# Two expert tiles ahead of the plan: part of the expert work placed between the last routing steps of a gated cross-attention and mixture-of-experts layer

## The chip, the cores and the metric

The kernel runs on one core of a Trainium2 chip. The metric is the device time of one execution in microseconds. Five engines run their own instruction streams, in order, and meet in semaphores: TensorE (PE, matmuls and transposes), VectorE (DVE), ScalarE (ACT), GpSimd (POOL) and SyncE (SP, which here only issues DMAs). ACT and POOL issue DMAs too; POOL issues the indirect ones, which scatter rows to addresses held in a tile.

## The reference, cut to what matters

8 batches of 256 tokens, width 256. First a cross-attention with 16 heads to 120 keys per batch, then a mixture of 8 experts with two experts chosen per token.

```python
x = x + tanh(g_xattn) * attention(layernorm(x), ctx, ctx, mask)   # tanh(logits) * C, softmax, @ W_out.T
xn = layernorm(x)
top_w, top_idx = top_k(xn @ W_gate, 2)            # 8 experts
top_w = softmax(top_w)
for e in range(8):
    h = gelu(xn @ W_in[e] + b_in[e])              # 256 -> 1024
    y = h @ W_out[e] + b_out[e]                   # 1024 -> 256
    out += combine[..., e] * y                    # zero for tokens that did not choose e
x = x + tanh(g_ffn) * out
```

## The kernel before, in words

**First half, batches.** A loop over batches is written out by hand, engine by engine, as a software pipeline: `step(b)` on each engine holds work of several batches. On ACT it is the tanh of half the heads of batch b (`bounded`, L443), copies of batch b-2's transposed rows (`xn2_turned`, L467), batch b-1's attention values (`keep_values`, L436) and batch b+1's queries (`queries`, L428), then the exponentials (`weigh`, L453) and a small exponential of the gap between the two best gate values (`choice`, L461). On PE it is the scores of b (L887), the transposes (L862), the spreading of the inverse sums (`spread`, L925), the gate of b-2 (L957), the projection of b-1 (L935), the values of b (L905, L914) and the rank of b-2 (L968, L969). DVE normalises, splits float32 operands into a high and a low float32r half (`split_keys`, `low_query` L565), multiplies the attention values (`attend`), chooses the two experts (`choose`), adds the residual (L584) and works out each row's slot (`slots`, L629 to L651). POOL computes reciprocal roots as a power (`rstd`, L321, L323) and sends each batch's rows to `slot_rows` in DRAM with four indirect DMAs (`send`, L338). In SP's queue stand the loads, a pad at each expert's second tile (L263) and each batch's x rows to `out` (L267).

**Slots.** In `slot_rows` each expert has a region of `CAP` rows. The slot of a row is the expert's running base plus its rank within the batch, so an expert's rows are dense from the region's start. When all batches are ranked, `plan` holds per expert the first tile number, the end, the last row and the count of tiles of 256 rows (at least 2). A pad of zero-weight rows is written behind the last row of each expert (`end_with_pad`, L229).

**Second half, tiles.** For each tile SP reads 256 rows into `xs` (L279), PE turns them (`turn_slots`), DVE splits them (`turned`, L780, L782), PE does the first product in three float32r parts (L1026, 48 matmuls), ACT two Gelus per block (L516: one to a float32r high part, one in full), DVE the low part (`low`, L811), PE the second product (L1039 with the high part, L1045 with the low), DVE weighs the rows (L840) and POOL adds them to `out` with two indirect DMAs (L398). Beside it DVE splits the next expert's weights, half of each matrix per tile. PE runs a device loop over pairs of experts, and in it a loop over each expert's tiles. Between the halves PE waits for all ranks and all sends (L1049 to L1051) and issues some matmuls of the identity (`keep_busy`, L997).

Memory of the second half (`w_in_sb1`, `w_out_sb1`, `xs`, `hid` and others) lies over tiles of the first (`probs`, `keys_raw`, `keys`, `vals`). The 8 PSUM banks are shared by hand.

## Time and profile before

| what | us |
|---|---|
| median of 3 runs | 379.09 (376.65 to 379.96) |
| the profiled execution | 377.35 |
| its span, first to last instruction | 375.5 |
| PE busy in the span | 328.7 (88%) |
| DVE, ACT, POOL busy | 269.1, 193.5, 129.8 |
| mean granted TensorE clock | 0.95 of 2.4 GHz |

An engine's busy time is the time in which it had an instruction in work. A row of the timeline gives start, duration and engine, and in brackets how long the engine stood before it and what released it. The granted clock has two levels, 1.2 GHz (0.5) and 2.4 GHz (1.0); figures between them are means over a stretch.

### The profile page before, as it was taken

To read this page: it belongs to the slowest core of one execution; us is meant where nothing else is said; L and a number is where in the kernel's file an instruction comes from. 1 tells how busy PE (TensorE), PEld (TensorE's weight loads), DVE (VectorE), ACT (ScalarE), POOL (GpSimd) and SP (SyncE) were. 2 spreads that over 40 slices of the span, in tenths; PEclk is the share of its full clock that TensorE was granted. 3 is DMA by queue.
4 is the path that set the end of the run, shared out by engine and by line. 5 is a ranking of instruction groups with operands and counts; after the bars stand their busy time and mean duration, and the time that the engine had idled before them with its cause. 6 is when DMAs were issued, how large, how long until landed. Compare 5 with 4: busy or idle time off the path is not lost.

```text
span 375.5 us, 9705 instructions
## 1 busy us (share of the span) xinstructions
PE 328.7 (88%) x3384; PEld 306.9 (82%) x3385; DVE 269.1 (72%) x713; ACT 193.5 (52%) x375; POOL 129.8 (35%) x169
## 2 busy tenths in 40 slices
PE   7398888988972289999999999999999999999990
PEld 7366777767752279999999999999999999999990
DVE  3626788988665148878887889879798888885560
ACT  2479897778912023664346533664356523663340
POOL 2431257455466400334213332333124431333213
PEclk9779999999996579999999999999999999999996
DMA  6998345164122247235639347284229422333112
GB/s 182 309 292 254 90 165 177 52 214 169 58 86 85 87 102 236 28 58 147 191 44 286 62 110 227 28 246 105 42 28 266 99 42 39 60 56 53 35 24 28
DMA packets 35028, 45.63 MB, mean 122 GB/s; under 512 B 3136, under 2 KB 30784, under 8 KB 34880
## 3 DMA queue, kind: packets, MB, share of 16 engines
q1 hardware_dynamic: 24184, 30.30, 27.6%
q0 software_dynamic: 7088, 9.51, 14.3%
q10 hardware_dynamic: 3735, 5.55, 4.7%
q8 instruction: 13, 0.21, 0.2%
q14 instruction: 8, 0.06, 0.0%
HBM read 29.49 MB, written 15.86 MB: 121 GB/s over the span
## 4 chain that ended last, share of the span: by engine, by line
PE 72%; DVE 9%; POOL 7%; issue 6%; DMA 3%; ACT 2%; SPq 0%; POOLq 0%; DVEq 0%
PE bank L1026 29%; PE bank L1039 19%; PE bank L1045 10%; PE bank L862 4%; POOL slot_rows L338 4%; PE bank L887 3%; PE bank L935 2%; PE bank L905 2%; POOL rstd L323 2%; PE bank L914 2%; DVE bn L532 1%; DMA x_all<-x 1%; DVE x_all L584 1%; ACT probs L443 1%; PE bank L957 1%
## 5 line engine op out<-in xcount | busy, mean ns | idle before, releaser
L516 ACT ACTIVATE hid_parts<-bank,b_in_now 128x256 fp32r<-128x256 f32 x152 | 66.3, 508 | 124.7 <-PE bank L1026 124.7
L398 POOL DMA_INDIRECT out<-y_sb,dest_i x38 | 68.9, 1814 | 173.2 <-DVE y_sb L840 167.4
L1026 PE MATMUL bank<-xs_t,w_in_sb 128*128 128x256 f32 x912 | 112.1, 282 | 3.2 <-issue 3.0
L1026 PEld LDWEIGHTS bank<-xs_t,w_in_sb 128*128 128x128 f32 x912 | 109.4, 189 | 4.9 <-issue 4.3
L1039 PE MATMUL bank<-w_out_sb,hid_parts 128*128 128x256 f32 x608 | 76.7, 283 | 0.0
L1039 PEld LDWEIGHTS bank<-w_out_sb,hid_parts 128*128 128x128 f32 x608 | 73.3, 189 | 0.0
L516 ACT ACTIVATE hid<-bank,b_in_now 128x256 f32<-128x256 f32 x152 | 66.9, 520 | 0.0
L811 DVE TENSOR_TENSOR hid_parts<-hid,hid_parts 128x512 fp32r<-128x512 f32 x76 | 51.9, 685 | 10.9 <-ACT hid L516 10.7
L1045 PE MATMUL bank<-w_out_sb,hid_parts 128*128 128x256 f32 x304 | 39.0, 281 | 0.0
L1045 PEld LDWEIGHTS bank<-w_out_sb,hid_parts 128*128 128x128 f32 x304 | 37.3, 188 | 0.0
L443 ACT ACTIVATE probs<-bank,scal 120x2048 f32<-120x2048 f32 x16 | 31.4, 1964 | 10.1 <-PE bank L887 10.1
L338 POOL DMA_INDIRECT slot_rows<-pay,slot_i x32 | 32.3, 1011 | 10.2 <-issue 7.0
L453 ACT ACTIVATE probs<-probs,key_bias,scal 120x2048 f32<-120x2048 f32 x16 | 33.5, 2092 | 0.1
L780 DVE CAST xs_t<-bank 128x512 fp32r<-128x512 f32 x20 | 13.8, 691 | 26.3 <-PE bank L862 26.3
L690 DVE TENSOR_TENSOR w_in_sb<-w_in_raw,w_in_sb x17 | 20.8, 1225 | 2.6 <-DVE w_in_sb L685 1.6
L935 PE MATMUL bank<-wo_sb,att_t 128*128 128x256 f32 x64 | 15.7, 389 | 7.7 <-DVE top_i L608 6.6
L321 POOL TENSOR_SCALAR ve<-mv 128x2 f32<-128x2 f32 x16 | 3.7, 234 | 53.6 <-DVE mv L536 53.5
L700 DVE TENSOR_TENSOR w_out_sb<-w_out_raw,w_out_sb x17 | 20.7, 1217 | 0.0
L887 PE MATMUL bank<-q_t,keys 32*120 32x256 f32 x384 | 16.8, 308 | 4.3 <-ACT probs L443 2.4
L997 PE MATMUL bank<-ident 128*128 128x128 f32 x56 | 11.7, 396 | 10.1 <-DMA slot_rows<-pay,slot_i 8.4
L905 PE MATMUL bank<-probs,ones_pad 120*32 120x128 f32 x512 | 18.1, 285 | 2.7 <-ACT probs L453 2.7
L887 PEld LDWEIGHTS bank<-q_t,keys 32*120 32x120 f32 x384 | 13.4, 193 | 7.6 <-issue 5.2
(119 smaller groups left out, 371.2 us busy)
## 6 DMA issues: line engine op xcount, KB each, us to landing
w_in_raw<-w_in SPq DMA_DIRECT2D x6, 1024.0 KB, 5.9
w_out_raw<-w_out SPq DMA_DIRECT2D x6, 1024.0 KB, 9.5
xs<-slot_rows SPq DMA_DIRECT2D x20, 260.0 KB
slot_rows<-pad SPq DMA_DIRECT2D x16, 260.0 KB, 5.8
out<-x_all SPq DMA_DIRECT2D x8, 256.0 KB, 3.4
w_in_raw<-w_in ACTq DMA_DIRECT2D x2, 1024.0 KB, 5.4
w_out_raw<-w_out ACTq DMA_DIRECT2D x2, 1024.0 KB, 7.9
keys_raw<-keys_dram SPq DMA_DIRECT2D x8, 240.0 KB, 10.7
```

The lines of the kernel that those rows point to most:

```text
L338: pool.indirect_dma_start(out=slots_dram, out_offset=bass.IndirectOffsetOnAxis(ap=slot_i[b % 2][:, k, s:s + 1], axis=0), in_=pay[b % 2][:, ...
L398: pool.indirect_dma_start(out=out, out_offset=bass.IndirectOffsetOnAxis(ap=dest_i[:, s:s + 1], axis=0), in_=y_sb[:, s, :], in_offset=None, ...
L443: act.activation(probs[:, b % 2, c * CH:(c + 1) * CH, :], SC[0:NK, :, :].rearrange("k r (h q) -> k (r h) q", q=S), ACT.Tanh, scale=scal2[0 ...
L453: act.activation(both, both, ACT.Exp, bias=key_bias[:, b:b + 1], scale=scal2[0:NK, 1:2]).then_inc(exp_done, 1)
L516: ins = act.activation(out[:, m + k, :], HB[m // 2][:, k * SLOT:(k + 1) * SLOT], ACT.Gelu, bias=b_in_now[i][:, m + k:m + k + 1])
L811: dve.tensor_tensor(hid_parts[:, 1, 2 * m:2 * m + 2, :], hid[:, 2 * m:2 * m + 2, :], hid_parts[:, 0, 2 * m:2 * m + 2, :], ALU.subtract).th ...
L887: ins = pe.matmul(SC[0:NK, r, p * S:(p + 1) * S], k[rows, k_part, c * PH + p, :], q[rows, q_part, c, :], start=((k_part, q_part) == PARTS[ ...
L905: ins = pe.matmul(SV[r * ROWS:(r + 1) * ROWS, :], ones_pad[:, v, :], probs[:, b % 2, h, s * P:(s + 1) * P], start=(v == 0), stop=(v == SUM ...
L935: ins = pe.matmul(AT[:, s * D:(s + 1) * D], att_t[:, c, s * P:(s + 1) * P], wo_sb[:, c, :], start=(c == 0), stop=(c == DC - 1))
L1026: ins = pe.matmul(HB[m // 2][:, (m % 2) * SLOT:(m % 2 + 1) * SLOT], w_in_sb[i][:, w_part, c, m * P:(m + 1) * P], xs_t[:, x_part, c, :], st ...
L1039: pe.matmul(YB[s][:, 0:D], hid_parts[:, 0, m, s * P:(s + 1) * P], w_out_sb[i][:, w_part, m, :], start=(m == 0 and w_part == 0), stop=False)
L1045: ins = pe.matmul(YB[s][:, 0:D], hid_parts[:, 1, m, s * P:(s + 1) * P], w_out_sb[i][:, 0, m, :], start=False, stop=(m == FC - 1))
```

## The change

- *Two tiles early.* Once batches 0 to 4 are ranked (`CLOSED` = 5), the bases of experts 0 and 1 are set to at least `first_row`, the region's row 256. Their first 256 rows are then closed, and one tile of each is computed before the plan is there, written out by hand and mixed with the last steps on PE, ACT and DVE. Each region gets 256 rows more; `first_row` is the region's second tile, where later tiles of all experts begin. `plan` counts the tiles behind the early ones, at least one for expert 0 and two for the others.
- *Weights.* The high halves of expert 1's weights are made by two ACT copies (128x2048), the low halves by DVE, ahead of the plan. SP loads the weights of expert 2 before the plan and those of expert 3 after the early tiles.
- *Choice on POOL.* The exponential of the gap becomes a power of e on POOL, at the head of POOL's step.
- *Order of the steps.* PE turns the queries of b+1 behind the gate; ACT copies them behind the second tanh; DVE makes their low half behind the norm; POOL computes the next root between the first and the second send; DVE's inverse of the last batch comes earlier. In the start, DVE's low half of batch 0's queries comes ahead of batch 1's statistics.
- *Loop.* PE's loop over pairs of experts is written out. The identity matmuls between the halves go. The conversion of weights on DVE waits for the low part of the hidden block in the place of its own high half.

```diff
-            pool.wait_ge(plan_done, 1)
             pool.wait_ge(base_out, 16 * B)
...
+            def choice(b):
+                pool.wait_ge(gap_done, b + 1)
+                pool.tensor_tensor(egap[:, :], euler[:, :], gap[:, :], ALU.pow).then_inc(egap_done, 1)
...
+                        if between is not None and k == 0 and s == 0:
+                            rstd(between, mv1, ve1, mv1_done, ve1_done, rstd1, rstd1_done)
             def step(b):
+                if 0 <= b - 2:
+                    choice(b - 2)
                 if 0 <= b - 1 < B:
                     rstd(b - 1, mv2, ve2, mv2_done, ve2_done, rstd2, rstd2_done)
                 if 0 <= b - 2:
-                    send(b - 2)
-                if b + 3 < B:
+                    send(b - 2, b + 3 if b + 3 < B else None)
+                elif b + 3 < B:
                     rstd(b + 3, mv1, ve1, mv1_done, ve1_done, rstd1, rstd1_done)
```

SP, behind the rows of batch 5 (`base_rows` is the store at L267):

```diff
+            for i in range(2):
+                sp.wait_ge(sent[i], 16 * TOPK * ST * ((CLOSED + 1 - i) // 2))
+            sp.wait_ge(klo_done, B // 2)
+            sp.wait_ge(xs_free, 1)
+            sp.dma_start(xs[:, :, :], slots_view[0, 0]).then_inc(xs_in, 16)
+            base_rows(B - 2)
+            sp.wait_ge(xs_free, 2)
+            sp.dma_start(xs[:, :, :], slots_view[1, 0]).then_inc(xs_in, 16)
+            base_rows(B - 1)
+            sp.wait_ge(w_split, 1)
+            sp.dma_start(w_in_raw[0][:, :, :], w_in_view[2]).then_inc(w_in_in[0], 16)
+            sp.dma_start(w_out_raw[0][:, :, :], w_out_view[2]).then_inc(w_out_in[0], 16)
             sp.wait_ge(plan_done, 1)
             end_with_pad(sp, 0, pad_out)
```

ACT, behind the last step:

```diff
+            act.wait_ge(av_done, 2 * B)
+            act.wait_ge(w_in_in[1], 16)
+            act.activation(w_in_sb[1][:, 0, :, :], w_in_raw[1][:, :, :], ACT.Copy).then_inc(next_high, 1)
+            xn2_turned(B - 2)
+            act.wait_ge(w_out_in[1], 16)
+            act.activation(w_out_sb[1][:, 0, :, :], w_out_raw[1][:, :, :], ACT.Copy).then_inc(next_high, 1)
+            act.activation(warm[:, :], scal2[:, 0:1], ACT.Gelu)
...
+            act.wait_ge(b_in_done, EARLY)
+            gelus(0, 0, (0,))
+            xn2_turned(B - 1)
+            gelus(0, 0, (1, 2, 3))
+            gelus(1, 1, range(HP))
```

DVE, behind the step of the last batch:

```diff
+            last = B - 1
+            turned(0)
+            attend(last)
+            keep_tail(0)
+            low_next_w_in(0)
+            residual(last)
+            choose(last - 1)
+            norm2(last)
+            slots(last - 1)
+            low(0, 0)
+            meta(0, 0)
+            choose(last)
+            slots(last)
+            turned(1)
+            keep_tail(1)
+            for m in range(1, HP):
+                low(m, 0)
+            low_next_w_in(1)
+            make_plan()
+            for c in range(2):
+                low_next_w_out(c)
+            rows_out(0, 0)
+            meta(1, 1)
+            for m in range(HP):
+                low(m, 1)
+            turned(2)
+            keep_tail(2)
+            rows_out(1, 1)
```

PE, behind the step of batch 6:

```diff
-            pe.wait_ge(rank_read, B)
-            for i in range(2):
-                pe.wait_ge(sent[i], 16 * TOPK * NT // 2)
-            keep_busy(IN_GAP)
-            turn_slots(0)
-            keep_busy(BEHIND)
...
+            values(last, 1)
+            pe.wait_ge(tanh_done, B * DC)
+            turn_slots(0)
+            spread(last)
+            turn_xn2(last - 1)
+            project(last)
+            gate(last - 1)
+            pe.wait_ge(w_split, 1)
+            pe.wait_ge(xs_t_done, 1)
+            first_product(0, 0, (0, 1, 2))
+            rank(last - 1)
+            first_product(0, 0, (3,))
+            turn_xn2(last)
+            first_product(0, 0, (4,))
+            gate(last)
+            first_product(0, 0, (5, 6))
+            rank(last)
+            first_product(0, 0, (7,))
+            pe.wait_ge(xn2_t_done, B)
+            turn_slots(1)
+            pe.wait_ge(rank_read, B)
+            second_product_high(0, 0)
+            second_product_low(0, 0)
+            pe.wait_ge(xs_t_done, 2)
+            pe.wait_ge(next_low, DC)
+            first_product(1, 1, range(FC))
+            pe.wait_ge(next_low, 2 * DC)
+            second_product_high(1, 1)
+            turn_slots(2)
+            second_product_low(1, 1)
...
             pe.wait_ge(plan_done, 1)
-            with pe.Fori(0, NPAIR) as i:
-                expert(2 * i, 0)
-                expert(2 * i + 1, 1)
+            first = EARLY
+            for e in range(E):
+                first = expert(e, first)
```

## Rows read from the trace of the kernel before

**Rows 1.** Busy time by stretch: length, each engine's busy us (instructions), PEclk, DMA share, GB/s.
```profile
72.00:84.00 12.00, 10.51 (x180) 8.26 (x179) 10.19 (x37) 9.58 (x8) 6.94 (x12) 1.00 0.48 164
108.00:120.00 12.00, 5.44 (x32) 4.65 (x30) 6.52 (x36) 1.16 (x4) 7.69 (x13) 0.85 0.25 89
120.00:136.00 16.00, 5.95 (x26) 5.30 (x26) 4.23 (x23) 1.33 (x2) 5.42 (x9) 0.50 0.26 84
```
**Rows 2.** Waits: engine, tile, line, what was waited for; us in total, times, longest.
```profile
POOL out L398 <- DVE y_sb L840: 167.4, 19, 22.4
PE bank L997 <- DMA slot_rows<-pay,slot_i: 8.4, 1, 8.4
...
SPq L278 <- DMA slot_rows<-pad: 0.5, 1, 0.5
```
**Rows 3.** The chain that ended last, second half: start, us, what.
```profile
130.71 2.69 DMA xs<-slot_rows
...
136.07 6.34 PE bank L1026 x48
...
160.61 5.88 PE bank L1026 x48
...
172.61 5.61 PE bank L1026 x48
...
178.66 3.79 PE bank L1039 x32
182.45 1.89 PE bank L1045 x16
...
363.75 1.90 PE bank L1045 x16
```
**Rows 4.** Timeline of ACT in the first steps: start, us, engine, line, operation [idle before].
```profile
16.72 0.60 ACT L428 ACTIVATE q_t<-bank 128x512 fp32r<-128x512 f32 x1 [2.78 <-PE bank L862]
...
24.49 1.97 ACT L443 ACTIVATE probs<-bank,scal 120x2048 f32<-120x2048 f32 x1 [1.21 <-PE bank L887]
...
35.06 1.97 ACT L443 ACTIVATE probs<-bank,scal 120x2048 f32<-120x2048 f32 x1 [0.28 <-PE bank L887]
```
**Rows 5.** Timeline of later steps: two waits, and the last batch's first tanh.
```profile
64.59 1.97 PE L935 MATMUL bank<-wo_sb,att_t 128*128 128x256 f32 x8 [0.98 <-DVE top_i L608]
...
66.11 0.73 DVE L548 TENSOR_SCALAR xn<-x_all,mv,rstd 128x256 f32<-128x256 f32 x2 [1.02 <-POOL rstd L323]
...
93.60 1.97 ACT L443 ACTIVATE probs<-bank,scal 120x2048 f32<-120x2048 f32 x1 [1.06 <-PE bank L887]
```
**Rows 6.** Timeline from the last batch's first half to the first expert tile.
```profile
99.99 2.35 DVE L672 TENSOR_TENSOR w_out_sb<-w_out_raw,w_out_sb 128x1024 fp32r<-128x1024 f32 x2
...
109.71 0.20 ACT L461 ACTIVATE egap<-gap 128x2 f32<-128x2 f32 x1 [2.32 <-DVE gap L612]
...
109.76 1.97 PE L935 MATMUL bank<-wo_sb,att_t 128*128 128x256 f32 x8 [0.85 <-DVE top_i L608]
...
113.98 0.72 POOL L323 TENSOR_TENSOR rstd<-ve,minus_half 128x2 f32<-128x2 f32 x1
...
118.55 0.96 POOL L338 DMA_INDIRECT slot_rows<-pay,slot_i  x1 [0.30 <-issue]
...
120.22 0.20 PE L968 MATMUL bank<-member,tri 128*128 128x16 bf16 x1 [1.40 <-DVE member L622]
...
124.38 0.40 SPq L229 DMA_DIRECT2D slot_rows<-pad  x1
...
134.60 0.69 DVE L780 CAST xs_t<-bank 128x512 fp32r<-128x512 f32 x1 [11.19 <-PE bank L862]
```
**Rows 7.** DMA issues: tile, queue, count, KB each, median us to landing.
```profile
out<-x_all SPq DMA_DIRECT2D x8, 256.0 KB, 3.4
```
**Rows 8.** Busy time by stretch, two microseconds each, columns as in the first group.
```profile
112.00:114.00 2.00, 0.00 (x0) 0.00 (x0) 1.90 (x10) 0.00 (x0) 0.24 (x2) 1.00 0.38 132
...
116.00:118.00 2.00, 1.31 (x8) 1.07 (x7) 0.00 (x0) 0.60 (x1) 1.70 (x2) 0.58 0.19 67
```

More of the change, by code:

```diff
@@ L406, in expert @@
                     results(t)
+            for t in range(EARLY):
+                results(t)
+            pool.wait_ge(plan_done, 1)
             with pool.Fori(0, E) as e:
@@ L481, in step @@
                     bounded(b, 1)
[L482 to L483 removed]
+                if b + 1 < B:
+                    queries(b + 1)
                 if b < B:
@@ L751, in _ @@
             dve.wait_ge(consts_done, 1)
-            for b in range(2, B + 2):
+            for b in range(2, B):
                 step(b)
@@ L1007, in _ @@
             pe.wait_ge(consts_done, 1)
-            for b in range(2, B + 2):
+            for b in range(2, B - 1):
                 step(b)
@@ L1012, in turn_slots, with first_product @@
                 pe.wait_ge(xs_in, (t + 1) * 16)
-                turn(XT, xs).then_inc(tx_done, 1)
-            def expert(e, i):
-                first = pe.value_load(plan[0:1, bass.ds(e, 1)], min_val=0, max_val=MAXT)
-                end = pe.value_load(plan[0:1, bass.ds(e + E, 1)], min_val=1, max_val=MAXT)
+                turn(XT if later(t, 1) else HB[HP - 1], xs).then_inc(tx_done, 1)
+            def first_product(i, t, ms):
+                for m in ms:
+                    for c in range(DC):
+                        for w_part, x_part in PARTS:
+                            ins = pe.matmul(HB[m // 2][:, (m % 2) * SLOT:(m % 2 + 1) * SLOT],
+                                            w_in_sb[i][:, w_part, c, m * P:(m + 1) * P], xs_t[:, x_part, c, :],
+                                            start=(c == 0 and (w_part, x_part) == PARTS[0]),
+                                            stop=(c == DC - 1 and (w_part, x_part) == PARTS[-1]))
+                    if m % 2:
+                        ins.then_inc(h_done, 1)
@@ new lines, in second_product_low @@
+            def second_product_low(i, t):
+                for s in range(SS):
+                    for m in range(FC):
+                        if m % 2 == 0 and s == 0:
+                            pe.wait_ge(hid_low, t * HP + (m // 2 + 1))
+                        ins = pe.matmul(YB[s][:, 0:D], hid_parts[:, 1, m, s * P:(s + 1) * P],
+                                        w_out_sb[i][:, 0, m, :], start=False, stop=(m == FC - 1))
+                    ins.then_inc(y_done, 1)
+            last = B - 1
@@ new lines, in _ @@
+            scores(last, 1)
+            spread(last - 1)
+            gate(last - 2)
+            project(last - 1)
+            values(last, 0)
+            rank(last - 2)
+            values(last, 1)
[8 more added lines that the diff above has]
+            first_product(0, 0, (0, 1, 2))
```

252 lines of the change are left out of this document (143 added, 109 removed).

## The prediction

> **What bounds the kernel now.** I read the busy table by stretch first, then the list of waits, the chain that ended last, and last the instruction timeline of the start and of the hand-over between the two halves.
>
> The table of stretches shows where TensorE (PE) has room [rows 1]. In the attention and routing part it is busy for 10.5 of 12 us (72 to 84 us), but from 108 to 136 us it works 5.44 + 5.95 of 28 us. That is the hand-over: the last two batches go through projection, gate, choice, rank and slot arithmetic, the last rows are sent to DRAM, and only when all have landed are the first expert rows read back. The list of waits names the last part of it: PE stood 8.4 us for the sends [rows 2]. The same list says that POOL waited 19 times for finished rows, two scatters each time, so there are 19 expert tiles [rows 2].
>
> The chain shows that behind the hand-over PE sets the time alone [rows 3]. The first tile starts at 136.07, the third at 160.61, the last product ends at 365.65: 229.58 / 19 = 12.08 us a tile, of which 5.61 are the first product, 3.79 and 1.89 the two parts of the second. The span ends at 375.5, 9.85 us later (last scatters). The profiled execution took 377.35 us; the median of the three runs is 379.09, so 1.74 us are added at the end.
>
> The timeline of the start shows ACT waiting: the copy of batch 1's queries waited 2.78 us for PE's transpose, and the first exponential is queued behind it, so that the tanh of batch 1 starts at 24.49 and that of batch 2 at 35.06 [rows 4]. In the steps after that, PE waits 0.98 us for the choice ahead of each projection, and DVE 1.02 us for the POOL's reciprocal root, which stands behind four sends [rows 5].
>
> **The change, part by part.** I take T, the start of the tanh of the last batch (93.60 in the trace [rows 5]), as the mark: what moves T is the new order of the steps, what lies behind T is the hand-over.
>
> *Are there fewer tiles?* Counting the routing of the reference on its inputs, experts 0 and 1 have 298 and 382 rows after five batches and 426 and 563 in all. Both early tiles of 256 are full; 170 and 307 rows are left, one and two tiles. So 2 early tiles and 17 others make 19: no PE work is saved. All that can be gained is that two tiles fill idle PE time.
>
> *Moves T.* (a) ACT does the first exponential before the query copy, so the 2.78 us are no longer in front of it. By hand: first exponential at about 14.0 (bounded by DVE's shift constants), query copy at 18.1, exp of the second half until 20.7; PE's values run beside it; tanh of batch 1 at 20.7 instead of 24.49. Batch 1 loses another wait of the same kind: tanh of batch 2 at 30.4 instead of 35.06, a lead of 4.7. (b) In the later steps POOL computes the root behind the first send instead of the fourth: DVE's 1.02 us go. PE's transpose of the queries moves into the 0.98 us in front of the projection. Against that the query copy now comes after the second tanh on ACT, and DVE's low half of the queries waits for it, about 0.7 to 0.9 us a step. These nearly cancel: my steps come to 11.4 to 12.0 us where the trace has (93.60 - 35.06) / 5 = 11.71. T becomes about 89.3: **lead 4.3 us**. Bounds: zero (the steps eat it) and 7 (the later steps save half a microsecond each as well).
>
> *The choice weight on POOL.* The exp of 0.20 us on ACT becomes a power on POOL; the nearest row is the root's power, 0.72 us [rows 6]. In a plain step it is covered: its reader on DVE comes some 4 us later. In the hand-over the cover is gone, because POOL serves in order: the weight of batch 7 stands behind the four sends of batch 6, and DVE's slot arithmetic of batch 7 waits for it, with everything of the early tile queued behind on DVE. The Trainium skill (GPSIMD Engine Reference, 4.1 Engine selection) puts elementwise work on VectorE and not on GPSIMD, so it speaks against this edit; rows 6 agree with 0.72 against 0.20. With the weight taken out of POOL's queue, batch 7's slots would come some 3 us sooner by my sum: 355 by the rule, 358 by the row.
>
> *Behind T, PE's order.* Before: projection of batch 7 at T+16.2, its rank at T+26.6 [rows 6]. After: rows of the first early tile are sent by T-4, are in SBUF by about T+2 and are turned at T+12, behind the values. DVE's two split operations (0.69 each [rows 6]) come in front of batch 7's attention product, but that chain is about 1 us ahead, since the reciprocal moved up. So the projection stays near T+16. The gate of batch 6 follows, then products of the early tile in the gaps; 5.61 us of first product fit between T+18.5 and T+27.6. DVE's norm of batch 7 waits for POOL's power of batch 6 ahead of the root (about 1.4 us), so the rank of batch 7 stays at T+26.7.
>
> Batch 6's slots now come after that norm, so its sends start near T+24.4. Each takes 0.96 + 0.30 [rows 6], four end at T+29.3, the power at T+30.1, and the ranks of batch 7 are read at **T+31.2**. PE waits here for about 3 us, since the second product needs that bank.
>
> From there PE is the chain again: 3.79 + 1.89 for the rest of the first early tile (T+36.9), 5.61 for the second's first product (T+42.5), 3.79 (T+46.3), 1.89 and, as what is left of 12.08, 0.8 for turning the next rows and the loop entry: T+49. Beside it DVE must convert the halves of expert 1's weights: 2.35 us for two of them [rows 6], the first pair ready at T+36.6, only 0.3 us ahead of PE; plan, second pair and output rows end at T+42.5, again just in time. ACT copies 128x2048 twice: no such row; between 0.6 (a 512-wide copy [rows 4]) and twice 1.97 (tanh of 120x2048 [rows 5]), I take 2.1, nearest to the latter, and both lie behind the last exponential where ACT had nothing to do. The Gelus run beside PE's products as in a plain tile.
>
> *The next rows.* SP must write the pad of expert 0 (after the plan, T+38.5, issue one us later), wait for it, and read tile 3. Before, the pad was issued at 124.38 [rows 6], SP waited for it, last of all, until the read at 130.71 (0.5 us [rows 2]), and the read took 2.69 [rows 3]. By those 6.3 us the rows come at T+48.5, where PE wants them at T+46.3. But then it ran beside the sends; a store of nearly the same size lands in 3.4 us at the median [rows 7], and by that the rows come in time. I take 1 us of wait between 0 and 2.5. **First plain tile at T+50** (49 to 52).
>
> *The plain tiles.* PE's loop over pairs of experts is written out: same instructions, one loop entry per expert. The trace's average is kept; bounds -1.2 us (three returns saved) and +2 us (new code per expert).
>
> **Sum.** Third tile before: 160.61 = T + 67.0. After: T + 50, gain 17.0; lead 4.3. 377.35 - 21.3 = 356.05, plus 1.74 to the median: **358 us**.
>
> **Rivals.**
> *No lead* (0.15): the later query copy costs each step what the start gained. For it: DVE is busy 10.2 of 12 us in those steps [rows 1], so a new wait on it has little slack to go into. Then 358 + 4.3 = 362.
> *A clock dip* (0.10): the granted clock was full while PE stood at 112 to 114 us and fell to 0.58 at 116 to 118 [rows 8]. PE's 3 us at T+28 might do the same; then the next 3.8 us of product run at 1.2 GHz, +3.8: 362. The Trainium skill (TensorE: Matmul & The Clock Gate, Loop structure matters more than you think) says that waits between matmuls let the clock drop; rows 8 agree for a wait a little longer than this one.
> *Late rows* (0.08): the pad takes its 6.3 us or the weights' two megabytes on SP's queue delay it: first plain tile at T+52, 360.
> *Steps shorten too* (0.05): lead 7 and the rows in time: 354.
> *More tiles than counted* (0.03): that is, the change does not do what it says. Were the early tiles extra, 21 tiles: 358 + 2 x 12.08 = 382, no gain. The count speaks against it.
> *Half clock through the hand-over* (0.04), the other side: PE's small pieces between waits never bring the clock back. PE's work from T+12 to T+49 is two tiles' products, 22.6, plus about 7 of turns, projection and gates: 29.7 us at 2.4 GHz. At 1.2 GHz it takes 29.7 more: 388, slower by 2%. It decides from 21.3 us of that on. Before, PE was at half clock through exactly this stretch, but almost idle [rows 1, 8].
>
> **How the numbers follow.** The forecast has 0.55, with its own range 354 to 362. The range 350 to 366 takes in no lead, the dip, late rows and most of the shorter steps, and leaves out 0.07 of other mechanisms and some of the forecast's own tails. A measurement of this kernel tells about 1% from no change. Faster by over 1% are all cases but the last two, 0.93; within 1%, 0.03; slower, 0.04.
>
> **What the next profile would show.** Right: the tanh of batch 1 near 20.7 and of batch 2 near 30.4; T near 89; still 19 tiles, two of them written out ahead; POOL's power of batch 7 directly behind four sends and DVE's reading behind it; first plain tile near 139. Wrong: T unmoved, a granted clock of 0.5 between T+12 and T+49, or a plain tile longer than 12.1 us. My sum is most fragile at DVE's order behind T, where one late operation holds all the others.

## The result, and the profile after

The changed kernel takes 353.28 us (median of 4 runs, 352.84 to 354.74) beside 378.61 for the kernel before on the same chip: ratio 0.934, 95% interval 0.931 to 0.938. The forecast was 358 (350 to 366). The direction and the range were right; the median is 4.7 us below the forecast.

The profiled execution of the changed kernel took 353.65 us with a span of 351.7. The span before was 375.5, so 23.8 us went. Its parts come from the same marks that the prediction used: T (first tanh of the last batch), the first plain tile, the last product.

| part | before | after | gain, us | forecast |
|---|---|---|---|---|
| T [rows 5] | 93.60 | 90.55 | 3.05 | 4.3 |
| third tile in the order of tiles, from T [rows 3] | 67.01 | 49.86 | 17.15 | 17.0 |
| the 17 tiles from there to the last product's end | 205.04 | 201.46 | 3.58 | 0 |
| from there to the span's end | 9.85 | 9.83 | 0.02 | 0 |

The waits, after (engine, tile, line, what was waited for; us in total, times, longest):

```profile
POOL out L442 <- DVE y_sb L885: 148.3, 19, 9.7
...
DVE den L683 <- POOL egap L354: 3.8, 1, 3.8
...
PE bank L1144 <- DVE base L697: 2.9, 1, 2.9
...
DVE pay L648 <- DMA slot_rows<-pay,slot_i: 2.5, 2, 1.5
```

There are still 19 pairs of scatters, so 19 tiles. PE's wait of 8.4 us for the sends [rows 2] is gone. What stands in its place is PE's 2.9 us for the ranks of batch 7, and above it DVE's 3.8 us for the choice weight on POOL. New is DVE's wait for the sends of an earlier batch (L648 writes into the buffer that they read).

The busy table by stretch, after (columns as in [rows 1]):

```profile
108.00:120.00 12.00, 9.12 (x74) 8.21 (x73) 6.79 (x41) 7.56 (x19) 7.59 (x13) 1.00 0.78 257
120.00:136.00 16.00, 14.83 (x112) 14.83 (x113) 13.07 (x40) 5.87 (x16) 9.21 (x11) 0.89 0.37 102
```

Between 108 and 136 us PE now works 23.95 of 28 us, against 11.39 [rows 1]. That is the whole idea of the change, seen in two rows.

The hand-over in the timeline, after, in order of time:

```profile
112.17 0.73 DVE L648 TENSOR_SCALAR pay<-x_all,mv,rstd 128x256 f32<-128x256 f32 x2 [1.35 <-POOL rstd L350]
...
118.73 0.96 POOL L370 DMA_INDIRECT slot_rows<-pay,slot_i  x1 [0.30 <-issue]
119.70 0.75 POOL L354 TENSOR_TENSOR egap<-euler,gap 128x2 f32<-128x2 f32 x1
120.48 0.17 DVE L683 TENSOR_SCALAR den<-egap 128x2 f32<-128x2 f32 x1 [3.77 <-POOL egap L354]
...
121.17 5.60 PE L1144 MATMUL bank<-w_out_sb,hid_parts 128*128 128x256 f32 x32 [2.94 <-DVE base L697]
...
128.59 0.41 SPq L232 DMA_DIRECT2D slot_rows<-pad  x1
...
131.45 0.40 SPq L299 DMA_DIRECT2D xs<-slot_rows  x1
...
137.92 0.60 PE L971 MATMUL bank<-ident,xs 128*128 128x128 f32 x4
```

The power for batch 7 stands right behind the fourth send, DVE's reading right behind the power, and PE's second product behind that. The product takes 5.60 instead of 3.79 us: the granted clock fell, as the stretches of two us show.

```profile
122.00:124.00 2.00, 2.00 (x11) 2.00 (x11) 1.97 (x5) 0.00 (x0) 1.23 (x2) 0.50 0.00 0
124.00:126.00 2.00, 2.00 (x15) 2.00 (x15) 2.00 (x4) 0.00 (x0) 1.69 (x2) 0.78 0.36 129
```

The pad is issued at T+38.0, the read 2.86 us later, and PE turns the rows without a wait.

The chain after, second half: the two early tiles' products, the first plain tile, the last product (start, us, what).

```profile
121.17 5.60 PE bank L1144 x32
...
128.70 5.60 PE bank L1130 x48
134.29 3.79 PE bank L1144 x32
...
140.41 5.75 PE bank L1130 x48
...
339.97 1.90 PE bank L1152 x16
```

(341.87 - 140.41) / 17 = 11.85 us for a plain tile; before, (365.65 - 160.61) / 17 = 12.06 [rows 3].

### The profile page after: what moved, and what is told of

Its sections match the earlier page's. It is cut to its first block, busy times and chain, and to the rows that moved or that the text cites. A ratio compares the mean times of both kernels' runs of the same rounds, so it can differ in the third digit from the quotient of the medians.

```text
span 351.7 us, 9511 instructions
## 1 busy us (share of the span) xinstructions
PE 322.6 (92%) x3364; PEld 300.7 (85%) x3364; DVE 260.0 (74%) x706; ACT 195.3 (56%) x369; POOL 135.0 (38%) x181
## 4 chain that ended last, share of the span: by engine, by line
PE 60%; DVE 13%; issue 7%; ACT 7%; POOL 6%; DMA 5%; DVEq 2%; POOLq 0%
PE bank L1130 25%; PE bank L1144 18%; PE bank L1152 9%; DMA slot_rows<-pay,slot_i 4%; ACT probs L500 3%; PE bank L971 3%; POOL slot_rows L370 3%; DVE hid_parts L869 2%; ACT probs L490 2%; POOL rstd L350 2%; DMA x_all<-x 1%; DVE bn L586 1%; PE bank L1014 1%; PE bank L1046 1%; PE bank L996 1%
## 5 line engine op out<-in xcount | busy, mean ns | idle before, releaser
L442 POOL DMA_INDIRECT out<-y_sb,dest_i x38 | 63.5, 1670 | 154.1 <-DVE y_sb L885 148.3
L1144 PE MATMUL bank<-w_out_sb,hid_parts 128*128 128x256 f32 x608 | 78.1, 287 | 2.9 <-DVE base L697 2.9
L1144 PEld LDWEIGHTS bank<-w_out_sb,hid_parts 128*128 128x128 f32 x608 | 74.8, 192 | 3.2 <-DVE base L697 3.2
L1152 PE MATMUL bank<-w_out_sb,hid_parts 128*128 128x256 f32 x304 | 39.8, 282 | 0.3 <-DVE hid_parts L869 0.2
L370 POOL DMA_INDIRECT slot_rows<-pay,slot_i x32 | 34.1, 1067 | 10.6 <-issue 7.0
L1152 PEld LDWEIGHTS bank<-w_out_sb,hid_parts 128*128 128x128 f32 x304 | 37.5, 188 | 0.8 <-DVE hid_parts L869 0.7
L885 DVE SCALAR_TENSOR_TENSOR y_sb<-bank,wgt,b_wgt 128x256 f32<-128x256 f32 x38 | 16.9, 480 | 3.8 <-PE bank L1152 3.1
L753 DVE TENSOR_TENSOR w_in_sb<-w_in_raw,w_in_sb x14 | 17.2, 1226 | 2.2 <-DVE hid_parts L869 1.7
L1046 PEld LDWEIGHTS bank<-wo_sb,att_t 128*128 128x128 f32 x64 | 11.5, 189 | 6.8 <-issue 2.8
L1023 PE MATMUL bank<-probs,vals 120*32 120x256 f32 x256 | 17.2, 388 | 0.0
```

The lines of the kernel that those rows point to most:

```text
L370: pool.indirect_dma_start(out=slots_dram, out_offset=bass.IndirectOffsetOnAxis(ap=slot_i[b % 2][:, k, s:s + 1], axis=0), in_=pay[b % 2][:, ...
L442: pool.indirect_dma_start(out=out, out_offset=bass.IndirectOffsetOnAxis(ap=dest_i[:, s:s + 1], axis=0), in_=y_sb[:, s, :], in_offset=None, ...
L1046: ins = pe.matmul(AT[:, s * D:(s + 1) * D], att_t[:, c, s * P:(s + 1) * P], wo_sb[:, c, :], start=(c == 0), stop=(c == DC - 1))
L1144: pe.matmul(YB[s][:, 0:D], hid_parts[:, 0, m, s * P:(s + 1) * P], w_out_sb[i][:, w_part, m, :], start=(m == 0 and w_part == 0), stop=False)
L1152: ins = pe.matmul(YB[s][:, 0:D], hid_parts[:, 1, m, s * P:(s + 1) * P], w_out_sb[i][:, 0, m, :], start=False, stop=(m == FC - 1))
```

## The experiments

Three questions were open: where the gain comes from, part by part; why the lead is smaller and the plain tiles shorter than forecast; and what bounds the hand-over now. Each edit is to the changed kernel where nothing else is said.

### The parts alone

**The loop written out, and nothing else** (from the kernel before; `expert` then reads its end at a fixed address and takes its first tile's number over from the expert before):

```diff
-            with pe.Fori(0, NPAIR) as i:
-                expert(2 * i, 0)
-                expert(2 * i + 1, 1)
+            first = 0
+            for e in range(E):
+                first = expert(e, first)
```

> The kernel before with one edit: PE's device loop over pairs of experts is written out, one loop per expert. Theory A: the tiles of the changed kernel are shorter (17 tiles in 201.5 us, 11.85 each, against 12.06) because a PE loop that falls through into the next expert's code pays neither the 0.24 to 0.65 us of issue nor the slower first product at the loop entries; then all 19 tiles gain about 0.2 us each, 4 us in all: 374.5 against 378.5. Rival B: the shorter tiles come from DVE, whose weight conversions no longer wait for their own high half; then this kernel is within 0.5 us of the one before.

373.71 us, ratio 0.988 (0.984 to 0.992). The groups of PE in the second half (busy us, mean ns | idle before, by what), first the kernel before, then this one:

```profile
L1026 PE MATMUL bank<-xs_t,w_in_sb 128*128 128x256 f32 x912 | 112.1, 282 | 3.2 <-issue 3.0 <-DVE xs_t L782 0.2
```

```profile
L1026 PE MATMUL bank<-xs_t,w_in_sb 128*128 128x256 f32 x912 | 111.8, 282 | 0.2 <-DVE xs_t L782 0.2
```

Three us of idle "issue" ahead of first products are gone, and tiles take (361.17 - 135.79) / 19 = 11.86 us against 12.08, as in the changed kernel. So this edit alone gives the 3.6 us of the plain tiles, and the other order on DVE is not needed for it. The price was not three returns alone: in the kernel before, the 3.0 us stand at seven places, one for each change of expert, and the first product behind such a place took 5.87 to 6.02 us in the chain instead of 5.61 to 5.76. Two of the seven places, in the kernel before:

```profile
160.61 5.88 PE L1026 MATMUL bank<-xs_t,w_in_sb 128*128 128x256 f32 x48 [0.24 <-issue]
...
196.71 6.02 PE L1026 MATMUL bank<-xs_t,w_in_sb 128*128 128x256 f32 x48 [0.65 <-issue]
```

The first is the step from expert 0 to expert 1, inside the loop's body, where nothing returns; four places are of this kind, with 0.24 to 0.26 us each. The second is the step from expert 1 to expert 2, one of the three returns of the pair loop, with 0.65 to 0.66 us each. The edit takes away two things at once, the pair loop and the reading of two tile numbers per expert at computed places of `plan` (one at a fixed place is left). Which of them the 0.25 us belong to was not run apart.

**The order of the attention steps, and nothing else** (from the kernel before, with the choice left on ACT):

```diff
-                if b + 1 < B:
-                    turn_queries(b + 1)
                 if 0 <= b - 1 < B:
                     spread(b - 1)
                 if 0 <= b - 2:
                     gate(b - 2)
+                if b + 1 < B:
+                    turn_queries(b + 1)
```

and in the same way the query copy on ACT, the low half of the queries on DVE and the next root between POOL's sends.

> The kernel before with the new order of the attention steps alone (queries later on PE, ACT and DVE, the root between the sends on POOL); no early tiles, the gap's exponential stays on ACT. Theory A: the new order gives the lead seen at the last batch's tanh (90.55 against 93.60) and all of it reaches the end: 375.5, 3 us less. Rival B: the lead is eaten in the hand-over, which has its own chain: within 1 us of before. Both expect the tanh of batch 1 near 20.6 and of batch 2 near 30.5.

377.22 us, ratio 0.997 (0.994 to 1.000). The lead is there (T 90.63, 2.97 us), and the first tile starts 2.37 us earlier; the span is 2.0 us shorter. The first tile in its chain:

```profile
133.70 6.40 PE bank L1029 x47
```

Two thirds of the lead reach the end in this execution; by the medians it is 1.3 us, at the edge of what can be measured.

**The changed kernel with the old order of the steps** (the last diff and its like, the other way round; the first batch's low half in its old place too):

> The changed kernel with the order of the attention steps put back (queries early on PE, ACT and DVE, the root behind the fourth send); the early tiles, the weight on POOL and the written-out loop stay. If the parts add up, as spans say (3.05 us lead, 17.15 of the hand-over, 3.6 of the loop), this kernel loses the lead and only that: the last batch's tanh near 93.6, 356.3 us. Rival: the early tiles need the new order (the inverse and the rows in time), and it loses 5 us or more.

355.67 us, ratio 0.938 (0.934 to 0.942): 1.8 us of span more than the changed kernel, where 3 were expected. T is 93.49, and the first plain tile comes at T+48.80, 1.06 sooner behind T than in the changed kernel. PE waits as long for the ranks as there, and yet the clock holds (the second view has the granted clock, 1.00, third figure from the end):

```profile
124.66 4.02 PE L1141 MATMUL bank<-w_out_sb,hid_parts 128*128 128x256 f32 x32 [2.96 <-DVE base L695]
```

```profile
124.00:126.00 2.00, 1.34 (x11) 1.34 (x12) 1.86 (x10) 0.00 (x0) 0.75 (x5) 1.00 0.04 15
```

The product behind the wait took 4.02 us, against 5.60 in the changed kernel. So the same wait came with 1.6 us of half clock in one kernel and with none in the other. A wait of 1.69 us for DVE's norm just before (116.44) left the clock full here as well.

### Why the lead is 3 and not 4.3 us

At the first tanh of batch 2 (30.46 after; forecast 30.4) the changed kernel is 4.60 us ahead (forecast 4.7). That goes in the steps from batch 4 to 5 and from 6 to 7, which take 13.45 and 12.50 us. The chain of the changed kernel in these steps:

```profile
48.73 6.79 DMA slot_rows<-pay,slot_i
55.55 0.79 DVE pay L648 x2
...
73.47 6.28 DMA slot_rows<-pay,slot_i
```

The last send of a batch lands only after 6 to 7 us, and DVE's norm, which overwrites that buffer, waits for it. ACT issues a load of one megabyte at 48.91 and two at 73.73 and 74.14, right beside these sends. Two runs move the loads. The first issues all five megabytes ahead of step 2:

```diff
-            step(2)
             act.dma_start(w_out_raw[0][:, :, :], w_out_view[0]).then_inc(w_out_in[0], 16)
-            step(3)
             act.dma_start(b_out_sb[:, :, :], b_out.partition_broadcast(P)).then_inc(bias_in, 16)
-            step(4)
-            step(5)
             act.dma_start(w_in_raw[1][:, :, :], w_in_view[1]).then_inc(w_in_in[1], 16)
             act.dma_start(w_out_raw[1][:, :, :], w_out_view[1]).then_inc(w_out_in[1], 16)
-            for b in range(6, B):
+            for b in range(2, B):
                 step(b)
```

> The changed kernel with one edit: the loads of the first two experts' weights and of the output bias (5 MB), which ACT issued ahead of steps 2, 3, 4 and 6, are all issued ahead of step 2. Theory A: the last sends of two batches took 6.79 and 6.28 us to land (2.5 before) because these loads ran on the same DMA engines, DVE's norm waited for them, and the steps from the fourth to the fifth tanh (13.45 us) and from the sixth to the seventh (12.50) lost about 1.8 and 1 us by it; without that T falls from 90.55 to about 87.7 and the time to 350.5. Rival B: the sends land late because of the other stores or of the root that now stands between them; then T stays within 0.5 us.

357.80 us, ratio 0.947 (0.942 to 0.951), slower than the change. ACT itself stood in the issue of the fifth load:

```profile
31.55 3.31 ACTq L537 DMA_DIRECT2D w_out_raw<-w_out  x1
34.96 1.97 ACT L490 ACTIVATE probs<-bank,scal 120x2048 f32<-120x2048 f32 x1 [5.30 <-issue]
...
96.22 1.97 ACT L490 ACTIVATE probs<-bank,scal 120x2048 f32<-120x2048 f32 x1 [1.89 <-PE bank L992]
```

The step from batch 2 to 3 then took 14.39 us, with PE at half clock from 35.4 to 45.7 us. But from batch 3 on the steps take 11.68, 11.74, 11.78 and 11.67 us: without loads beside the sends no step is long. The second run issues three of the loads one at a time, each behind the first tanh of a step (3, 4 and 5):

```diff
+            loads = {3: load_b_out, 4: load_w_in, 5: load_w_out}
...
             def step(b):
                 if b < B:
                     bounded(b, 0)
+                if b in loads:
+                    loads[b]()
...
```

> The changed kernel with the loads of the output bias and of the second expert's weights moved by half a step or more: each is issued alone, behind the first tanh of steps 3, 4 and 5, ahead of that step's sends, instead of behind them. Theory A: issued one by one they do not stall ACT's queue as five at once did (5.3 us), and they are done before DVE's norm needs the sends: steps of 11.7 us without the 13.45 and 12.50; T = 88, 2.5 us faster: 351. Rival B: the sends are late in any place, since there is no free time on the DMA engines: T stays at 90.5 or moves to other steps.

351.07 us, ratio 0.926 (0.921 to 0.932), the shortest of all. Its tanh rows:

```profile
53.47 1.97 ACT L490 ACTIVATE probs<-bank,scal 120x2048 f32<-120x2048 f32 x1 [1.90 <-PE bank L1003]
...
65.16 1.97 ACT L490 ACTIVATE probs<-bank,scal 120x2048 f32<-120x2048 f32 x1 [1.88 <-PE bank L1003]
...
76.84 1.97 ACT L490 ACTIVATE probs<-bank,scal 120x2048 f32<-120x2048 f32 x1 [1.88 <-PE bank L1003]
...
88.53 1.97 ACT L490 ACTIVATE probs<-bank,scal 120x2048 f32<-120x2048 f32 x1 [1.89 <-PE bank L1003]
```

All three steps take 11.7 us, T is 88.53, a lead of 5.1 us. So the order of the steps was worth what was forecast and some tenths more, and the loads beside the sends took 2 us of it. T is 2.0 us earlier than in the changed kernel, and the first plain tile (137.99) 2.4 us. These figures are of single executions. With the loads of the changed kernel T came at 90.55, 91.44 and 91.57 in three kernels whose work up to T is the same, with spread loads between 88.37 and 89.30 in six: the two groups lie apart, but inside each T varies by about 1 us.

### What bounds the hand-over

**The choice weight of batch 7 behind the first of the four sends of batch 6 instead of the fourth:**

```diff
                             in_=pay[b % 2][:, s, :], in_offset=None).then_inc(sent[b % 2], 16)
+                        if b == B - 2 and k == 0 and s == 0:
+                            choice(B - 1)
...
-                if 0 <= b - 2:
+                if 0 <= b - 2 < B - 1:
                     choice(b - 2)
```

> The changed kernel with one edit: POOL computes the last batch's gate weight behind the first of the four sends of the batch before, not behind the fourth. Theory A: DVE's wait for that weight (3.77 us) and with it PE's wait for the ranks (2.94 us) is on the chain; the ranks are read at about 117.6 instead of 121.1, PE goes on at about 118.2 with no wait, and the granted clock does not dip in the second product (3.79 us again instead of 5.60): 3 + 1.8 = about 4.8 us less, 348.5. Rival B: only the wait goes and what follows is held by DVE's conversions and the pad's rows: 1 to 2 us less, 352.

354.33 us, ratio 0.938 (0.933 to 0.943): no gain, and neither theory's time. The wait that it was made for is gone; others came:

```profile
113.52 0.73 DVE L650 TENSOR_SCALAR pay<-x_all,mv,rstd 128x256 f32<-128x256 f32 x2 [1.82 <-DMA slot_rows<-pay,slot_i]
...
114.31 0.91 PE L973 MATMUL bank<-ident,pay 128*128 128x128 f32 x4 [1.53 <-DVE pay L650]
...
117.86 2.91 PE L1132 MATMUL bank<-xs_t,w_in_sb 128*128 128x256 f32 x12
...
119.62 0.17 DVE L685 TENSOR_SCALAR den<-egap 128x2 f32<-128x2 f32 x1 [0.27 <-POOL egap L354]
...
122.18 4.00 PE L1146 MATMUL bank<-w_out_sb,hid_parts 128*128 128x256 f32 x32
```

DVE waits 0.27 instead of 3.77 us for the weight, and PE not at all for the ranks. But in this run the sends of batch 5 landed late, DVE's norm waited 1.82 us, PE 1.53, and from there PE ran at half clock (2.91 us for 12 matmuls that take 1.68 at full clock). What the edit saved was lost ahead of it; T too was 91.44, 0.89 us later than in the changed kernel, though nothing ahead of T was edited. Behind T the first plain tile (140.60) came at T+49.16, 0.7 us sooner than in the changed kernel.

**The changed kernel with 24 matmuls of the identity in PE's wait,** whose results nobody uses:

```diff
             turn_slots(1)
+            for _ in range(24):
+                pe.matmul(AT[:, 0:P], ident[:, :], ident[:, :], start=True, stop=True)
             pe.wait_ge(rank_read, B)
```

> The changed kernel with 24 matmuls of the identity into a free bank while PE waits for the ranks of the last batch (2.94 us of wait); their results are not used. Theory A: the granted clock then stays at 2.4 GHz, the first early tile's second product takes 3.79 us for its high part instead of 5.60, and the kernel is 1.8 us faster, 351.5, unless the matmuls overrun the wait. Rival B: the clock's fall comes from the lighter work before the wait, or the gain is taken up by a later wait for the weights' halves: within 0.5 us.

356.21 us, ratio 0.938 (0.933 to 0.943), no gain. The profiled execution (359.21 us, the slowest of the four) could not show what the edit was made for. T came at 91.57, the norm was late (PE waited 2.12 us for it), and the clock fell there. It was full again from 122.6 us on, before the filling began, and the ranks were read at 123.2, so there was no wait left to fill:

```profile
115.04 0.66 PE L971 MATMUL bank<-ident,pay 128*128 128x128 f32 x4 [2.12 <-DVE pay L648]
...
118.18 2.91 PE L1130 MATMUL bank<-xs_t,w_in_sb 128*128 128x256 f32 x12
...
122.95 5.52 PE L1184 MATMUL bank<-ident 128*128 128x128 f32 x48
```

```profile
123.00:124.00 1.00, 1.00 (x12) 1.00 (x11) 0.90 (x6) 1.00 (x4) 0.71 (x4) 1.00 0.00 0
```

The 24 matmuls took 5.4 us at full clock (1.00 in the last view), longer than the 2.94 us that they were to fill, and stood on the chain whole. Whether filling a wait keeps the clock up is not shown by this run.

**All of it together:** spread loads, the early choice weight, in the same step the root of batch 7 ahead of the choice of batch 6, and SP's loads of expert 2 behind the read of the first planned tile.

```diff
# POOL, step
-                if 0 <= b - 2 < B - 1:
+                if 0 <= b - 2 < B - 2:
                     choice(b - 2)
                 if 0 <= b - 1 < B:
                     rstd(b - 1, mv2, ve2, mv2_done, ve2_done, rstd2, rstd2_done)
+                if b - 2 == B - 2:
+                    choice(b - 2)
# SP
             base_rows(B - 1)
-            sp.wait_ge(w_split, 1)
-            sp.dma_start(w_in_raw[0][:, :, :], w_in_view[2]).then_inc(w_in_in[0], 16)
-            sp.dma_start(w_out_raw[0][:, :, :], w_out_view[2]).then_inc(w_out_in[0], 16)
...
             slots_then(0, 0, weights=False)
+            sp.wait_ge(w_split, 1)
+            sp.dma_start(w_in_raw[0][:, :, :], w_in_view[2]).then_inc(w_in_in[0], 16)
+            sp.dma_start(w_out_raw[0][:, :, :], w_out_view[2]).then_inc(w_out_in[0], 16)
```

> The changed kernel with four edits together: the loads as in e_mid; POOL's weight of the last batch behind the first send, as in e_choice; POOL's root of the last batch ahead of the weight of the batch before; and SP's loads of the third expert's weights behind the read of the first planned tile, out of the way of the last sends. Theory A: with the weight early, e_choice gained nothing because DVE's norm then waited 1.82 us for sends that these loads delayed and the clock fell there; without both the ranks are read about 4 us earlier and the clock stays up: first planned tile near T+45, T = 88, 345.5 us. Rival B: PE's own work behind T (29.7 us and the gaps between its pieces) bounds it, and only the lead and 1 or 2 us come: 349.5.

352.86 us, ratio 0.933 (0.926 to 0.939), not below the run with spread loads alone and far from both theories (345.5 and 349.5). PE begins the second product of the first early tile at 114.90, 6.3 us sooner than in the changed kernel, at full clock from 108 to 132 us. Then it stands, for the rows of the first planned tile:

```profile
126.42 2.94 DMA slot_rows<-pay,slot_i
...
131.17 3.58 DMA xs<-slot_rows
...
134.80 1.12 PE bank L982 x4
135.92 3.41 PE bank L1163 x16
139.33 0.85 PE bank L1141 x4
```

This is the chain of the kernel before over again: last sends, their landing, the read. The early tiles had covered it; with PE 6 us ahead they cover it no longer. PE waits 4.57 us for the rows, and the granted clock falls in that wait as well (at 133.5 us; 3.41 us for what takes 1.89).

**Which of these edits does it?** The first of two runs has the spread loads and SP's part of the last diff; the second has POOL's root ahead of the choice as well. Both leave the choice weight of batch 7 behind the four sends.

> The changed kernel with ACT's loads spread over three steps, as in the run that did that alone (351.1 us), and with SP's two loads of expert 2's weights moved behind the read of the first planned tile; the choice weight of batch 7 stays behind the four sends of batch 6. Theory A: those loads made the sends land late for DVE's last norm, so its wait of 2.5 us goes and with it PE's of 2.2 at 112 us; but the weight of batch 7 still comes behind the four sends, so PE waits about 3 us at its first second product in its place, the clock falls there, and little is gained: the first plain tile starts at 137.4 (138.0 with the loads where they were), 350.5 us. Rival B: the wait at 112 was the whole price of that stretch; first plain tile at 135.8, 349 us.

> As the run before it, with one thing more: in POOL's step of the last but one batch the root of batch 7 stands ahead of the choice weight of batch 6. Theory A: DVE's last norm no longer waits for the power ahead of the root (1.4 us in the changed kernel), the four sends of batch 6 start no later than before, so ranks are 0.7 to 1.4 us earlier, 349.5 us. Rival B: the sends of batch 6 set the ranks, and they start when the weight of batch 6 is there, which is now 0.7 later: no difference, or 0.7 us more than the run without it.

352.07 us (0.928, 0.922 to 0.934) and 351.67 us (0.927, 0.921 to 0.933). Without the early choice weight PE waits 2.97 us for the ranks in the first, with the product at 5.56 us, as in the changed kernel. That is theory A's mechanism, but not its figures: T was 89.30, 0.8 us later than with spread loads alone, the first plain tile 139.09 instead of 137.4, and the time 1.6 us above the 350.5 expected. In the second, where 349.5 us were expected, DVE's norm waited 1.9 us for sends that took 4.58 us to land, although SP loaded nothing beside them, and again the clock fell. So the weight loads are not the only thing that makes sends land late; what else does stays open. With the same order of work up to there, the landing of the last send of batch 5 took 3.2 us in one profiled execution (the run with the transposes moved, next) and 4.6 in another (the run after it).

**PE's transposes of the first planned tile behind the product, not ahead of it** (otherwise as the run with all of it together):

```diff
-            turn_slots(2)
             second_product_low(1, 1)
+            turn_slots(2)
```

> The run with spread loads, early choice weight, early root and late SP loads (352.9 us), where PE stood 4.57 us for the rows of the first planned tile with 1.9 us of second product queued behind the transposes that needed them. Here the transposes stand behind that product. Theory A: the last four sends and the read behind them now bound PE, so the rows come at 134.7 as before, PE's wait falls to about 2.7 us and the first plain tile starts when DVE has split the rows, near 137.2 instead of 139.3: 350.8 us. Rival B: the clock, which fell in that wait, is what costs; with 1.9 us of product less behind the wait at half clock, the start is at 136 and the run takes 349.5 us. If the rows come earlier than 133.5, neither holds, and PE's transposes held up POOL or DVE.

352.17 us, ratio 0.933 (0.925 to 0.942), where theory A had 350.8 and B 349.5. The rows come at 134.3, PE waits 1.83 us for them and 1.51 for DVE's split, and the plain tile starts at 136.50, between theory A (137.2) and B (136). Its first product then took 7.34 us, with PE at half clock from 136.1 to 139.5 us:

```profile
134.34 0.66 PE L982 MATMUL bank<-ident,xs 128*128 128x128 f32 x4 [1.83 <-DMA xs<-slot_rows]
136.50 7.34 PE L1141 MATMUL bank<-xs_t,w_in_sb 128*128 128x256 f32 x48 [1.51 <-DVE xs_t L859]
```

**DVE's conversion of expert 1's output weights moved behind the output rows,** to see what holds up the last sends (from the kernel with the transposes behind the product):

```diff
-            for c in range(2):
-                low_next_w_out(c)
             rows_out(0, 0)
             meta(1, 1)
+            for c in range(2):
+                low_next_w_out(c)
```

> The last run (spread loads, early choice weight, early root, late SP loads, transposes behind the product) with DVE's conversion of expert 1's output weights (two operations of 1.2 us with two operands in SBUF) moved behind the output rows of the first early tile. In the last run the second of the last four sends took 3.01 us beside that conversion (121.6 to 123.9) and the others 0.96 to 1.24. Theory A: DVE's operation holds POOL up, so the second send falls to 1.0 and a later one is stretched instead, or none if the sends are through; the last send ends 1 to 2 us earlier, the rows of the first planned tile come near 133, PE waits less than 1 us for them, 349.8 to 350.8 us. Rival B: that send is slow for its own reasons (its addresses, the queue): it stays at 3.0, the rows come at 134.3 and the time at 352, or PE waits for the converted weights at 126.7, which come up to 1.7 us later, and it is 353.

351.56 us, ratio 0.929 (0.924 to 0.934). First the run with the transposes moved, then this one, DVE's conversion (L909) and POOL's sends (L370):

```profile
121.59 2.34 DVE L909 TENSOR_TENSOR w_out_sb<-w_out_raw,w_out_sb 128x1024 fp32r<-128x1024 f32 x2
...
122.30 3.01 POOL L370 DMA_INDIRECT slot_rows<-pay,slot_i  x1 [0.30 <-issue]
```

```profile
125.11 1.07 POOL L370 DMA_INDIRECT slot_rows<-pay,slot_i  x1 [0.30 <-issue]
...
127.54 2.35 DVE L909 TENSOR_TENSOR w_out_sb<-w_out_raw,w_out_sb 128x1024 fp32r<-128x1024 f32 x2
...
127.75 1.84 POOL L370 DMA_INDIRECT slot_rows<-pay,slot_i  x1 [0.30 <-issue]
```

The second send is 1.07 instead of 3.01 us, and the one that now stands beside the conversion 1.84. The first took 1.73 instead of 1.05; it now stands beside another conversion of two SBUF operands (L902). The stretching went with the conversions. The time did not follow: in the profiled execution (353.41 us, the slowest of the four) the norm of batch 7 was late (it waited 1.8 us for sends), PE's second product started at 119.16 instead of 115.35, and PE was no longer ahead of the rows. So theory A is borne out by the rows of the sends, and its gain is not.

The six kernels with spread loads lie between 351.1 and 352.9 us, with intervals that overlap; which of them is best can't be told. Two chains end close together there: ranks with the clock behind them, and last sends with their reading. Against the changed kernel the one with spread loads alone has 0.926 (0.921 to 0.932) beside 0.934 (0.931 to 0.938): probably better, and its T shows where from.

## Why the prediction was right, and where its sum was not

- *No saved tile, PE's idle time is the gain.* Right: 19 tiles, and PE's busy time from 108 to 136 us rose from 11.4 to 24.0 us. The parts agree with the runs: written out alone the loop gives 4.5 us of span and the order alone 2.0; the kernel with the loop and the early tiles but the old order gains 22.0, so some 17.5 are the early tiles, with what goes along with them (the weight on POOL, no identity matmuls between the halves), which was not run apart.
- *The lead.* 4.3 forecast, 3.05 measured. The start was right to a tenth (tanh of batch 1 at 20.55, of batch 2 at 30.46). The step that failed is "these nearly cancel": the steps were summed as instructions on ACT, PE and DVE, without the landing of the sends, for which DVE had not waited before. With a norm that comes sooner it does, when a megabyte is loaded beside. The runs with moved loads show steps of 11.7 us, as forecast. The size of the loss varies: two further kernels with the same steps and loads had leads of 2.2 and 2.0 us.
- *The hand-over.* T+50 forecast, T+49.86 measured. That it is so near is partly chance. Ranks were read at T+30.6 (forecast 31.2), PE waited 2.94 us for them (about 3), DVE's norm 1.35 for the root (about 1.4). The clock dip, a rival of 0.10, came, but at 1.8 us instead of 3.8. Against it the pad's landing cost nothing: the read went out 2.86 us behind the pad's issue, below both of the rows weighed (3.4 and 6.3), and the 1 us of wait set for it did not occur. The rest is ranks read 0.6 us earlier and a turn of 0.44 us where 0.8 was set. Half clock through the whole hand-over, the rival that made the change a loss, did not come: 1.00 and 0.89 in its two stretches.
- *The clock.* By the Trainium skill (TensorE: Matmul & The Clock Gate, Loop structure matters more than you think) long waits between matmuls let the clock drop. The trace agrees here (0.50 behind 2.94 us) and in the run with the choice weight early (behind 1.53), and differs in the run with the old steps, where 1.69 and 2.96 us left it full. The wait's length alone did not decide it, and what did stays open.
- *The choice weight on POOL.* Right as a wait: 3.77 us on DVE, 2.94 on PE. The 3 us that its removal was to give were not to be had by that edit alone: late sends ate it in one run, the landing and reading of the last rows in the next. By the Trainium skill (GPSIMD Engine Reference, 4.1 Engine selection) the elementwise work belongs on VectorE; no run here put it there, and with the weight out of the way of the sends the time was no shorter. The row that was taken to agree (0.72 us against 0.20) sets POOL against ACT and says nothing of VectorE.
- *The plain tiles.* This term was mis-sized most: 0 with a bound of -1.2 for three returns, measured -3.6. Neither of its bounds came with a row, and of the other one, +2 us for new code per expert, no run shows anything. The row that showed it was in the trace before, 3.0 us of "issue" ahead of L1026, at all seven changes of expert and not only at three returns. What a return has more than another change, 0.4 us three times, is just the 1.2 of the bound; left out was what every change costs, 0.25 us and a slower product behind it. The inner loop, which the change keeps, is entered as often and shows no idle time in the written-out form.
- *From the execution to the median.* The sum for the profiled execution was 356.05, measured 353.65: 2.4 us below, which is -3.6 of tiles and +1.25 of lead. Another 2.1 come from the offset: 1.74 were added since the profiled execution before lay that far below its median; after, it lies 0.37 above.

## What to carry to other kernels

Work that fills an engine's idle stretch is worth the stretch less what the mixed order adds in waits; count the stretch from the chain, and then look at what was hidden under it (here the landing of sends and their reading), since that is the next bound. Before a step is shortened, list the transfers whose buffers it overwrites and what is loaded beside them: megabytes issued next to a scatter took back 2 of 5 us of lead here. Idle time marked "issue" in front of a loop's first instruction is to be counted place by place: it showed a gain that the count of returns had missed.

## What the runs showed of the hardware

- The landing of an indirect send of 128 rows took 2.4 to 2.6 us in a quiet stretch of the changed kernel (92.5 to 99 us). The last send of a batch took 6.3 and 6.8 beside loads of one megabyte issued from ACT, 4.0 in the changed kernel and 5.2 in the run with spread loads beside two issued from SP, and, with no weight load beside it, 3.2 or 3.3 in three executions and 4.6 in two.
- ACT stood 5.3 us when five loads of one megabyte were issued in a row; the fifth alone took 3.31 us to issue, the first 0.54.
- POOL's indirect sends took 0.96 to 1.1 us, and one took 3.01 beside two conversions with two SBUF operands each on DVE (2.34 us together); moved, the conversions stretched another send (1.84). The Trainium skill (SBUF — State Buffer, SBUF: two separate sides) states that DVE and GpSimd lock a shared port for a whole instruction, among others where DVE reads two operands from SBUF and GpSimd reads SBUF too; the traces agree in that the stretching goes with the conversions.
- With a loop over pairs of experts around the tiles' loop, and each expert's two tile numbers read at computed places, PE stood 0.24 to 0.26 us at a change of expert inside the pair and 0.65 to 0.66 at a return, and the product behind it took up to 0.4 us longer. Written out, with one number read at a fixed place and an inner loop still entered for each expert, neither is there.
- In the hand-over the granted clock fell to 0.5 just behind waits of PE of 1.53, 2.12 and 2.94 us (three kernels) and stayed at 1.0 through waits of 1.69 and 2.96 us in a fourth.
